# Reordering a TensorE schedule in fused attention: value products ahead of the maximum products, side work in odd slots

### What is the reference?

```python
def xattn(x_q, x_kv):                       # B=8, L=512, D=256, H=16 heads of 16
    q = split_heads(x_q @ wq.T + bq); k = split_heads(x_kv @ wk.T + bk); v = split_heads(x_kv @ wv.T + bv)
    scores = einsum('bhqd,bhkd->bhqk', q, k) / sqrt(16)
    out = einsum('bhqk,bhkd->bhqd', softmax(scores, axis=-1), v)
    return merge_heads(out) @ wo.T + bo

def ffn(x):                                 # E=8 experts, 2 per token, hidden 512
    probs = softmax((einsum('bsd,de->bse', x, Wg) + bg) / 5.0, axis=-1)
    vals, idx = top_k(probs, 2)
    gates = mask / (sum(mask, axis=-1, keepdims=True) + 1e-9)      # mask: vals at idx
    h = gelu(einsum('bsd,edh->besh', x, W1) + b1)
    return einsum('bse,besd->bsd', gates, einsum('besh,ehd->besd', h, W2) + b2)

x = x + xattn(layernorm(x), ctx)
x = x + ffn(layernorm(x))
```

### What was edited?

In a slot, TensorE's order was score product, maximum product, value product, side work. It becomes score product, value product, maximum product, side work. The value products stand in slots 1, 3, 5 and 7 in place of 0, 2, 4 and 6, one slot later for the same probabilities; ScalarE's copy of their finished output moves from slot 0 to 1. Of the side work, the value projections V0 and V1, the transposes XT0 and XT1, and the routing positions PX move to other slots (V0 and V1 are no longer in neighbouring ones), and so do three steps of the layer norm's statistics and one of the routing on VectorE. The work itself is the same.

```diff
 PREP = {(0, 1): "K0a", (0, 2): "K0b", (0, 3): "Q0a", (0, 5): "Q0b", (1, 1): "Q1", (1, 3): "K1a", (1, 4): "K1b",
-        (2, 2): "V0", (2, 3): "V1"}
-
-NEXT = {(2, 4): "XT0", (2, 6): "XT1", (3, 4): "CT0", (3, 6): "CT1"}
+        (2, 3): "V0", (2, 5): "V1"}
+
+NEXT = {(2, 7): "XT0", (3, 1): "XT1", (3, 4): "CT0", (3, 6): "CT1"}
 
 FIRST = {...
-         (1, 3): "Q1", (1, 5): "K1a", (1, 6): "K1b", (2, 2): "V0", (2, 3): "V1"}
+         (1, 3): "Q1", (1, 5): "K1a", (1, 6): "K1b", (2, 3): "V0", (2, 5): "V1"}
 
-LATE = {(1, 2): "PX"}
+LATE = {(0, 7): "PX"}
 
-LN = {(0, 3): "stats0", (0, 5): "stats1", (0, 6): "sums"}
+LN = {(0, 3): "stats0", (0, 6): "stats1", (1, 0): "sums"}
-ROUTE = {(0, 1): "softmax", (0, 2): "first", (0, 4): "second", (0, 7): "gates"}
+ROUTE = {(0, 1): "softmax", (0, 2): "first", (0, 4): "second", (0, 5): "gates"}
 
@@ scalar, body
-                        if p == 0 and u > 0:
+                        if p == 1 and u > 0:
                             take_o(u - 1)
@@ tensor, body
                         score_t(u, p)
+
+                        if p == 1 and u > 0:
+                            pv(u - 1, NT - 1)
+                        if p in (3, 5, 7):
+                            pv(u, (p - 3) // 2)
                         if u + 2 < G:
                             score(u + 2, p)
-                        if p == 0 and u > 0:
-                            pv(u - 1, NT - 1)
-                        if p in (2, 4, 6):
-                            pv(u, p // 2 - 1)
                         for name, b in units(i, g, p):
                             misc(name, b)
```

### What did one profiled run look like?

One profiled execution on the slowest core, in us unless ns is written; L12 is line 12 of the kernel. 1 busy time (PEld: TensorE's weight loads), 2 busy tenths in 40 slices (PEclk: granted clock), 3 DMA queues, 4 the chain that ended last, 5 costly groups with the idle time before them and its releaser, 6 DMA issues. The chain is left out here.

```text
span 919.7 us, 16264 instructions
## 1 busy us (share of the span) xinstructions
PE 788.0 (86%) x4697; PEld 471.5 (51%) x4697; DVE 625.7 (68%) x1111; ACT 453.5 (49%) x672; POOL 372.7 (41%) x343
## 2 busy tenths in 40 slices
PE   4869889999898999799799798642399999999995
PEld 2424334444343444343344333222289999999995
DVE  2186577787786677578577687627467777777774
ACT  2117666665764565566576565522144444344442
POOL 6133315427436417517514404331334444444444
PEclk9959999999999899899999989855599999999998
DMA  5743757567557357357447443225425545445441
GB/s 162 190 103 118 206 140 231 127 183 230 158 172 232 96 165 237 109 132 251 124 132 239 133 110 105 82 83 194 130 42 82 78 75 83 77 75 78 75 76 17
DMA packets 89083, 122.60 MB, mean 133 GB/s; under 512 B 15032, under 2 KB 51864, under 8 KB 88744
## 3 DMA queue, kind: packets, MB, share of 16 engines
q1 hardware_dynamic: 75704, 104.48, 39.8%
q0 software_dynamic: 13296, 17.09, 10.6%
HBM read 64.44 MB, written 57.22 MB: 132 GB/s over the span
## 5 line engine op out<-in xcount | busy, mean ns | idle before, releaser
L826 DVE TENSOR_REDUCE negm<-ring 128x2 f32<-128x1024 f32 x256 | 310.6, 1223 | 120.6 <-PE ring L1192 113.7
L754 ACT ACTIVATE probs<-ring 128x1024 f32<-128x1024 f32 x256 | 258.3, 1024 | 107.8 <-PE ring L1205 80.2
L677 POOL DMA_INDIRECT out<-y_sb,xs x71 | 110.6, 1557 | 150.8 <-DMA out<-y_sb,xs 87.7
L1218 PE MATMUL ps_pv<-probs,v_aug 128*32 128x512 f32 x1024 | 142.8, 631 | 5.3 <-ACT probs L754 5.2
L1192 PE MATMUL ring<-k_st,q_st 64*128 64x512 f32 x512 | 113.2, 441 | 26.0 <-ACT probs L754 19.9
L1205 PE MATMUL ring<-q_st,k_st 64*128 64x512 f32 x512 | 128.0, 499 | 5.2 <-DVE negm L826 5.1
L1205 PEld LDWEIGHTS ring<-q_st,k_st 64*128 64x128 f32 x512 | 49.2, 189 | 89.9 <-issue 68.8
L581 POOL DMA_INDIRECT xs_dram<-xg,rows x64 | 65.3, 1020 | 69.7 <-DVEq L989 51.7
L1360 PE MATMUL ring<-w_hi,hT_hi 128*128 x284 | 85.7, 302 | 0.1
L1360 PE MATMUL ring<-w_lo,hT_hi 128*128 x284 | 80.3, 283 | 0.0
L1360 PE MATMUL ring<-w_hi,hT_lo 128*128 x284 | 79.7, 281 | 0.0
(11 more groups left out here) (148 smaller groups left out, 1260.8 us busy)
## 6 DMA issues: line engine op xcount, KB each, us to landing
k_st<-k_dram SPq DMA_DIRECT2D x64, 192.0 KB
q_st<-q_dram SPq DMA_DIRECT2D x64, 192.0 KB
xs<-xs_dram SPq DMA_DIRECT2D x71, 132.5 KB
k_dram<-qk_hi SPq DMA_DIRECT2D x32, 256.0 KB
q_dram<-qk_hi SPq DMA_DIRECT2D x32, 256.0 KB, 2.8
o_dram<-oT SPq DMA_DIRECT2D x32, 256.0 KB, 2.1
kv<-in_ctx SPq DMA_DIRECT2D x8, 512.0 KB, 4.0
x_all<-in_x SPq DMA_DIRECT2D x8, 512.0 KB, 4.9
```

What stands on the lines that cost most here:

```text
L677: pool.indirect_dma_start(out=out, out_offset=bass.IndirectOffsetOnAxis(ap=xs[:, j % AHEAD, TOKEN:TOKEN + 1].bitcast(I32), axis=0), in_=y_ ...
L754: nc.scalar.activation(probs[:, kt, 2 * jp:2 * jp + 2, :], ring[st_op(u, p) % RINGS][:], ACT.Exp).then_inc(exp_done, 1)
L826: nc.vector.tensor_reduce(negm[:, v % 2, :, jp, kt], ring[mx_op(v, p) % RINGS][:], AX.X, ALU.max, negate=True).then_inc(max_free, 1)
L1218: mm = nc.tensor.matmul(ps_pv[2 * DH * j:2 * DH * (j + 1), :], v_aug[:, kt, HPG * g + j, :], probs[:, kt, j, :], start=(kt == 0), stop=(kt ...
```

### What were the times without the change?

| | |
|---|---|
| time, median of 3 runs | 916.14 us (911.22 to 923.6) |
| the profiled execution's own time | 921.52 us |
| its span in the trace | 919.7 us |
| mean granted TensorE clock | 0.926 of full speed |
| TensorE busy | 788.0 us (86%) |
| VectorE busy | 625.7 us (68%) |
| ScalarE busy | 453.5 us (49%) |
| GpSimd busy | 372.7 us (41%) |

### What did the forecast say?

The prediction took TensorE as the attention's busiest engine (78.87 of 86 us), working in order, with only idle time to win: 916 - 33 us of removed waits + 12 us of new ones = 895 us, range 877 to 917.

### What happened to the run time?

Change in run time: +2.3%.

The changed kernel took 937.36 us (median of 10 runs, 933.29 to 947.42) against 917.4 us for the kernel before, measured beside it (10 runs): ratio 1.0226, 95% interval 1.0178 to 1.0275. In a later session it took 932.04 us against 903.88 us, ratio 1.0294 (1.0198 to 1.0389). It is slower, where a gain of 2.3% had been forecast.

A forecast was written before the change was run, and what follows sets the result against it.

The forecast's parts named there:

- What can be won is idle time, and nothing of its work, which stays the same: TensorE in the attention: only its idle time, about 7 us of each 86, can be won; its work stays the same.
- The waits to be removed, 33 us: TensorE's waits before maximum product, value product and value projections: about 29 us go over 500 us, 33 over the attention.
- The waits behind ScalarE's exponential: Before the maximum product, 14 to 18 of 20.3 us go; before the value product, its 5.3 us go too.
- The 8 us to be won before the value projection: V0 no longer directly follows the last output projection's addition, nor V1 V0: some 8 of 11.5 us go.
- Something comes back, 12 us: Next odd score product may wait for VectorE: 0.3 to 0.5 us per pair without side work, some 30 pairs, about 12 us.

### Why was the prediction wrong?

The forecast was 895 us, 2.3% faster, with a range of 877 to 917 us. It held TensorE's work for unchanged, took 33 us of waits as gone and gave back 12 us for new waits. Measured: 2.3% slower in one session, 2.9% in a later one.

**The main cause: the new order makes the same products dearer, by parting products of one shape and by more time at the lower clock, and what it saves in waits comes back as other waits.** In the later session the attention (first to last exponential) grew from 519 to 543 us. TensorE's busy time rose by 22.6 us (472.45 to 495.09), its idle time by some 2 us; about 11 us of the busy time are the parting and 12 us the clock. (The two traces are 30 us apart in all; the other 6 us lie ahead of the attention and behind it and were not looked into.) In the first session the attention grew from 533 to 548 us, with 12.3 us more of busy time. There both traces had about the same time at the lower clock (50 and 53 us), so the parting is nearly all of it.

1. *"What can be won is idle time, and nothing of its work, which stays the same": this step failed first.* The work is the same, its price is not. A score product followed by its maximum product, both of 64 rows, takes 0.33 + 0.33 us. With the value product between them they take 0.44 + 0.43 us. A stretch of equal work without any idle time took 4.44 us before and 4.65 us changed; with the value product put ahead of both, so that they stand together again, it took 4.45 us. The tables and the order of work give the number of places where two such products stand side by side: 280 before, 194 changed. Over the whole attention 86 fewer cost 11 us: with the clock's share taken off, TensorE was busy for 462 us with 280 such places, 465 with 256 (two variants) and 473 with 194 (the changed kernel in both sessions and two variants). That is 0.12 us for each place; at 0.20 us it would have been 17 us. Where the products stand together, the second one's weights are loaded while the first runs, 0.23 us ahead; where they are parted, only when the product itself starts. The Trainium skill, "TensorEngine Tiling (Array Packing)", section "Key Properties", says that a change of tiling mode, unlike a change of tile, drains the engine. The trace agrees so far as it goes: the cost and the late weight load stand at the borders between products of different shape, 64 rows by 128 columns (L1205, L1192) and 128 rows by 32 columns (L1218).

2. *The waits to be removed, 33 us: right for two of the three.* The waits behind ScalarE's exponential, some 25 us over the attention, are gone but for the third unit. The 8 us to be won before the value projection were misread, a step that failed too. Its 11.5 us were for the most part a stall of TensorE about slot 2 of each sequence's third unit, and with the projection moved away the stall stands before the score product: 3.02 us before the one in the old kernel, 4.34 us before the other in the new one, in the same sequence. Around that place TensorE's idle time rose from 13.7 to 19.7 us in the first session and from 6.8 to 15.2 us in the later one.

3. *"Something comes back, 12 us": mis-sized.* Outside the stall some 20 us came back. The forecast had looked only at the odd score product: outside the stall its wait rose by 7 to 8 us. It missed the transposed maxima. They stand in slot 0 of each unit and need the reduction of slot 7; before, a value product of 1.06 us stood ahead of them, now nothing does: 6.0 us behind the reduction and 4.6 us behind the routing positions, which now share their bank just ahead of them. So outside the stall the idle time fell by only 5 to 7 us, from 40.3 to 33.6 us in the later session, and the stall took that back.

4. *The clock was not in the sum.* In the later session TensorE stood for 26 us of the attention at the lower of its two levels, 1.2 in place of 2.4 GHz, and for 56 us with the change (mean granted clock 0.98 and 0.95). The kernel before has once 50 and once 26 us of it, and 9.7 us more busy time with the 50: 0.40 us for each us. At that price 30 us more are 12 us. One such spell costs up to 1.5 us: the slot pair at the start of a sequence took 3.79 us at full clock and 5.29 us with a spell in it. The Trainium skill, "TensorE: Matmul & The Clock Gate", Part 1, says that the low rate is the default and activity lifts it. With the moved tables alone the trace fits that: TensorE had stood still for 1.44 us, and the value product behind it took 1.68 in place of 1.06 us. The changed kernel's trace fits it in part: four falls of the clock come within 2 us of the end of the third unit's stall, but those at 329, 401 and 473 us, at the start of a sequence, have no wait of over 0.1 us in the 14 us ahead. Why the clock falls there, and whether the new order as such lowers it, is open: in the first session both kernels had about the same.

**Order or tables?** The new order with the old tables took 953.34 us against 904.03 us, 5.5% slower; the new tables with the old order 923.31 us, 2.0% slower; both 2.9%. The theory that the order was good and the moved side work did all the harm is refuted by the 5.5%. But the tables do harm of their own, and by the clock: TensorE's idle time stayed (46.5 and 45.4 us), its busy time rose by 19 us, and at the price above some 17 us of that go with the 41 us more at the lower clock. The two costs don't add up. With both changes TensorE is at the lower clock for 27 us less than with the new order alone, and idle for 13 us less, 5 us of it in the stall; how the tables bring this about was not tried. The moved routing steps were no cause of their own that shows in the time: with them put back the changed kernel took 933.51 us, no gain.

**How far the parting carries.** With the value product ahead of both products, 62 of the 86 neighbours are restored. The kernel took 924.58 us in place of 932.04, its attention was 8.6 us shorter and TensorE's busy time 6.5 us; the wait behind the exponential rose from 5.8 to 12.1 us. It is still 2.4% slower than the kernel before. So the parting is shown as one cause, of 7 to 9 us by taking most of it away and of 11 us by the comparison of all traces. The clock's price is shown too, but not what brings the lower clock.

### What carries over to other kernels?

An idle gap in front of an instruction is only a gain if what is moved into it costs the same there: before interleaving, count the places where products of equal shape stand side by side, and price one border from the start-to-start distances of the trace (0.33 us joined, 0.44 us parted here), as an upper bound: over the whole attention a lost neighbour cost 0.12 us, not 0.20. Before a busy time is compared with another, compare the time at the lower clock: here one kernel differed from itself by 9.7 us. And ask of each instruction that the moved work stood in front of what it had been hiding: here the value product of 1.06 us had covered a wait for VectorE at the transposed maxima that the old kernel's profile hardly showed (0.3 us), and that became 10.6 us.

### What did the runs show that was not expected?

- The same kernel, unchanged, took 917.4 us in one session and 903.9 us in a later one. In the first seven sequences its slot pairs agreed to 0.15 us, except the first pair of a sequence (3.76 us, or 5.0 to 5.1 with a spell of the lower clock in it) and slots 0 to 3 of the third unit, where most of the difference lies. There TensorE's semaphores seem to come late: in the changed kernel's first trace a maximum product of 0.51 us that is recorded at 365.30 us releases VectorE only at 370.60. It is in every kernel of the study, and its cause was not found:

```profile
370.60 1.23 DVE L826 TENSOR_REDUCE negm<-ring 128x2 f32<-128x1024 f32 x1 [4.94 <-remote]
```

- Two changes that cost 5.5% and 2.0% alone cost 2.9% together.
